# One packing of all tokens, nine tiles run early and thirty later, loads by a table, results scattered back per tile

**Trace summary.** The page is one execution under the profiler, slowest core; times in us unless marked ns, Lnnn a source line. Parts: engine busy times, 40 slices in busy tenths (PEclk is TensorE's granted clock), DMA queues, the critical chain, the costliest instruction groups (busy, mean ns, idle before and its releaser), DMA issues.

```text
span 165.9 us, 2982 instructions
## 1 busy us (share of the span) xinstructions
PE 110.8 (67%) x676; PEld 92.0 (55%) x676; DVE 97.7 (59%) x385; ACT 68.9 (42%) x170; POOL 87.4 (53%) x105
## 2 busy tenths in 40 slices
PE   2689726612187635999998999999998899710000
PEld 2669716501066523987877787788777689510000
DVE  2564999799728804585754585455468565355023
ACT  4117757223353135464544664564554465300000
POOL 8634647879877787772002772000003777757730
PEclk9999985555558997899999999999999999995555
DMA  3799997111421103243331554232331453464511
GB/s 84 220 374 416 400 430 321 39 34 34 128 93 49 47 32 101 86 149 95 100 94 49 144 130 109 69 100 74 95 99 48 127 139 103 111 156 107 120 33 63
DMA packets 21464, 21.57 MB, mean 130 GB/s; under 512 B 2299, under 2 KB 18376, under 8 KB 21192
## 3 DMA queue, kind: packets, MB, share of 16 engines
q1 hardware_dynamic: 19400, 17.18, 31.6%
q0 software_dynamic: 2048, 4.20, 9.7%
HBM read 11.28 MB, written 10.09 MB: 129 GB/s over the span
## 4 chain that ended last, share of the span: by engine, by line
PE 51%; POOL 16%; issue 15%; DMA 6%; DVE 4%; ACT 2%; SPq 2%; POOLq 1%; DVEq 0%; ACTq 0%
PE bank L996 14%; POOL x_sorted L401 10%; PE bank L975 7%; PE bank L978 7%; PE bank L987 7%; PE bank L976 7%; PE bank L963 5%; DMA x<-x_rows 4%; POOL w_raw L411 2%; POOL w L391 2%; DMA w_raw<-y_sorted,slots 2%; ACT xn L491 2%; PE bank L921 2%; POOL rstd L385 1%; PE bank L941 1%
## 5 line engine op out<-in xcount | busy, mean ns | idle before, releaser
L411 POOL DMA_INDIRECT w_raw<-y_sorted,slots x32 | 32.6, 1018 | 50.6 <-DMA y_sorted<-ob 41.8
L401 POOL DMA_INDIRECT x_sorted<-xn,slots x32 | 32.1, 1004 | 11.8 <-issue 8.8
L794 DVE TENSOR_TENSOR y<-bank,sg 128x256 f32<-128x256 f32 x53 | 21.8, 423 | 22.1 <-ACT sg L513 21.4
L513 ACT ACTIVATE sg<-bank 128x256 f32<-128x256 f32 x53 | 20.2, 384 | 34.9 <-PE bank L978 33.9
L996 PE MATMUL bank<-w,yT 128*128 x212 | 28.7, 277 | 1.2 <-DVE ob L802 0.7
L975 PE MATMUL bank<-w,xhT 128*128 x53 | 24.0, 452 | 4.7 <-ACT xhT L506 4.7
L996 PEld LDWEIGHTS bank<-w,yT 128*128 128x128 f32 x212 | 26.2, 193 | 1.6 <-issue 1.6
L978 PE MATMUL bank<-w,xlT 128*128 x53 | 21.7, 409 | 0.0
L976 PE MATMUL bank<-w,xhT 128*128 x53 | 21.6, 408 | 0.0
L963 PE MATMUL bank<-ident,xt 128*128 128x128 f32 x53 | 11.7, 300 | 11.0 <-DVE w L734 6.4
L802 DVE COPY ob<-bank 128x256 f32<-128x256 f32 (+1 forms) x28 | 11.5, 410 | 12.4 <-PE bank L996 12.0
(11 more groups left out here) (115 smaller groups left out, 150.3 us busy)
## 6 DMA issues: line engine op xcount, KB each, us to landing
xt<-x_sorted SPq DMA_DIRECT2D x25, 128.0 KB, 2.3
y_sorted<-ob SPq DMA_DIRECT2D x25, 128.0 KB, 1.9
w_raw<-w_cols SPq DMA_DIRECT2D x4, 512.0 KB, 8.4
x_sorted<-zeros SPq DMA_DIRECT2D x2, 960.0 KB, 13.3
x_sorted<-zeros SPq DMA_DIRECT2D x1, 1472.0 KB, 16.8
x<-x_rows SPq DMA_DIRECT2D x4, 256.0 KB, 6.9
xT<-x_cols SPq DMA_DIRECT2D x4, 256.0 KB, 7.0
w<-w_cols SPq DMA_DIRECT2D x1, 1024.0 KB, 13.7
```

Of the source, the lines that this page charges most:

```text
L401: nc.gpsimd.indirect_dma_start(out=x_sorted[g], out_offset=bass.IndirectOffsetOnAxis(ap=slots[:, b, i:i + 1], axis=0), in_=xn2[:, b * J + ...
L411: nc.gpsimd.indirect_dma_start(out=ga[:, b, i, :], out_offset=None, in_=y_sorted[g], in_offset=bass.IndirectOffsetOnAxis(ap=slots[:, b, i: ...
L513: nc.scalar.activation(sg[:, k % NSG, :], h_ps[k % 2][:, 0:F], ACT.Silu).then_inc(s_sg, 1)
L794: nc.vector.tensor_tensor(y[:, k % NY, :], h_ps[k % 2][:, F:2 * F], sg[:, k % NSG, :], ALU.mult).then_inc(s_y, 1)
```

**Starting point.**

- median of 3 runs: 167.71 us (166.88 to 168.81)
- the profiled execution: 167.6 us
- its span, first to last instruction: 165.9 us
- TensorE busy, weight loads beside it: 110.8 us (67%), 92.0 us (55%)
- VectorE, ACT, GpSimd busy: 97.7 us (59%), 68.9 us (42%), 87.4 us (53%)
- DMA: 21.57 MB, mean 130 GB/s
- chain of waits: PE 51%, POOL 16%, issue 15%, DMA 6%

**Task.**

```
x = x + xattn(layernorm(x), ctx)          # 77 keys a batch, one head, softmax
h = layernorm(x)
probs = softmax(h @ router_w.T)           # 8 experts
w, sel = top_k(probs, 2)                  # two experts a token
out[t] = sum over the two e: w_e * (w2[e] @ (up * silu(gate))),  [gate, up] = w1[e] @ h[t]
x = x + out
```

**Patch.**

- **One packing.** There are no groups of batches any more. Each expert has room for all 2048 tokens and one tile in `x_sorted` (CAP rows), so a row's place is known as soon as its batch is counted (`place`, in the place of `keep_ranks` and `pack`). The tiles are then not contiguous in memory: `tile_rows` works out a table of tile starts, ten VectorE instructions a group.
- **Tiles.** A first group has the nine tiles that are full after two batches whatever the routing (`first_tiles`); the second has the other 30 (`early_left`, `other_tiles`; 8 counts and 8 counts make 16 segments). 39 tiles in 5 + 15 pairs. In `other_tiles` and the `tile_rows` that it calls, two instructions work on 16 x 16 columns, five on 30 x 16, nine on at most 30.
- **Loads.** SyncE reads each tile's row into a register and issues one DMA a tile at that row. Eight DMAs of 128 rows of zeros (`fill_pads`) go behind each expert's last row, also at rows from a register; the three big fills are gone.
- **Way back.** A row of `x_sorted` has a 129th number, its place among the results (516 bytes a row); `find_homes` (VectorE) makes the index column, and GpSimd scatters each tile's result straight to `y_tok` (`send_back`; rows that hold no token are left out by the bounds check). SyncE then loads a batch's results with two plain DMAs (`load_results`); the gathers are gone.
- **Queues.** All eight w1 remainders are on VectorE. Batch 0 is normalised by VectorE, the others by ACT, each into two copies with their own 129th number. TensorE's attention of batch 3 and its count stand before the loop, and so do VectorE's tables. All engines run the loop group by group, so a group's pipeline drains before the next begins. The router's weights are worked out once for all batches; `combine(0)` and `combine(1)` stand at the last two pairs. NX is 6 instead of 4, NOB 10 instead of 4.

```diff
-    GROUPS = [[0], [1, 2], [3]]
-    NT = [(2 * T * len(g) + E * (P - 1)) // P for g in GROUPS]
+    EARLY = 2
+    MOST = E * (P - 1)
+    NT_FULL = -(-(EARLY * 2 * T - MOST) // P)
+    NT_ALL = (B * 2 * T + MOST) // P
+    NT_EARLY = (EARLY * 2 * T + MOST) // P
+    NSPARE = NT_ALL - B * 2 * T // P
+    NT = [NT_FULL, NT_ALL - NT_FULL]
...
+    W = D + 1
+    CAP = B * T + P
+    SPARE_ROW = E * CAP
+    ROWS = SPARE_ROW + NSPARE * P
+    NOWHERE = float(1 << 20)
+    SEG = 2 * E
...
+    NX = 6
+    NOB = 10
-    W1_POOL = 6
+    TANH_AT = PFIRST[1] + 1
+    EARLY_PAIRS = pair_of(NT_EARLY - 1) + 1
+    COMB_AT = {PAIRS - 2 + b: b for b in range(EARLY)}
...
-            def fill(g):
+            def fill_spare():
                 sp.wait_ge(s_zeros, 1)
+                sp.dma_start(x_sorted[SPARE_ROW:ROWS, :].rearrange("(p n) d -> p (n d)", n=NSPARE), zeros[:]
+                             ).then_inc(s_spare, 16)
+            def fill_pads():
+                sp.wait_ge(s_fillr, 1)
+                sp.wait_ge(s_zeros, 1)
+                for e in range(E):
+                    row = sp.value_load(fill_r[0:1, e:e + 1], ...)
+                    sp.dma_start(x_sorted[bass.ds(row, P), :], zeros[:, 0:W]).then_inc(s_pads, 16)
             def load_pair(q):
                 g = group_of_pair(q)
                 if q >= NX:
                     sp.wait_ge(s_xT_ps, q - NX + 1)
+                    sp.wait_ge(s_home, q - NX + 1)
+                for i, k in enumerate(tiles_of(q)):
+                    slot = g * NTMAX + k - FIRST[g]
+                    row = sp.value_load(tab_r[0:1, slot:slot + 1], min_val=0, max_val=ROWS - P)
+                    sp.dma_start(xt[:, q % NX, i, :], x_sorted[bass.ds(row, P), :]).then_inc(s_xt[q % NX], 16)
+            def load_results(b, q_end):
+                for i in range(NOB):
+                    sp.wait_ge(s_back[i], back(q_end, i))
+                for c in range(2):
+                    a = (c * N + b * J) * P
+                    sp.dma_start(ga[:, b, c * J:(c + 1) * J, :],
+                                 y_tok[a:a + J * P, :].rearrange("(j p) d -> p j d", p=P)).then_inc(s_ga[b], 16)
...
+            fill_spare()
+            sp.wait_ge(s_tabr, 1)
+            for b in range(EARLY):
+                sp.wait_ge(s_scat[b], 16 * 2 * J)
+            for q in range(NPAIR[0]):
+                load_pair(q)
+            fill_pads()
+            sp.wait_ge(s_tabr, 2)
+            sp.wait_ge(s_spare, 16)
+            sp.wait_ge(s_pads, 16 * E)
+            for b in range(EARLY, B):
+                sp.wait_ge(s_scat[b], 16 * 2 * J)
+            for q in range(NPAIR[0], PAIRS):
+                load_pair(q)
+            for b in range(EARLY):
+                load_results(b, EARLY_PAIRS)
+            for b in range(EARLY):
+                store_out(b)
+            for b in range(EARLY, B):
+                load_results(b, PAIRS)
+            for b in range(EARLY, B):
                 store_out(b)
...
+            def scatter(b, c, j0=0, j1=J):
+                pool.wait_ge(s_homes, 1)
                 pool.wait_ge(s_slots, b + 1)
+                for j in range(j0, j1):
+                    if b == 0:
+                        pool.wait_ge(s_xn_v, j + 1)
+                    else:
+                        pool.wait_ge(s_xn_a, (b - 1) * J + j + 1)
                     i = c * J + j
                     nc.gpsimd.indirect_dma_start(
+                        out=x_sorted, out_offset=bass.IndirectOffsetOnAxis(ap=slots[:, b, i:i + 1], axis=0),
+                        in_=xn2[:, b * J + j, c, :], in_offset=None,
+                        bounds_check=ROWS - 1).then_inc(s_scat[b], 16)
+            def send_back(q):
+                pool.wait_ge(s_ob, q + 1)
+                pool.wait_ge(s_home, q + 1)
+                for i, k in enumerate(tiles_of(q)):
+                    nc.gpsimd.indirect_dma_start(
+                        out=y_tok, out_offset=bass.IndirectOffsetOnAxis(ap=home[:, k:k + 1], axis=0),
+                        in_=ob[:, q % NOB, i, :], in_offset=None,
+                        bounds_check=2 * N * P - 1, oob_is_err=False).then_inc(s_back[q % NOB], 16)
...
             first_norm(0)
             first_norm(1)
             first_norm(2)
-            split_w1(0)
-            split_w1(1)
             second_norm(0)
-            split_w1(2)
             scatter(0, 0)
+            scatter(0, 1, 0, 2)
             second_norm(1)
             first_norm(3)
-            scatter(0, 1)
-            split_w1(3)
-            split_w1(4)
+            scatter(0, 1, 2, J)
+            scatter(1, 0)
             second_norm(2)
-            split_w1(5)
-            scatter(1, 0)
             scatter(1, 1)
-            scatter(2, 0)
             second_norm(3)
-            scatter(2, 1)
-            scatter(3, 0)
-            scatter(3, 1)
-            for b in range(B):
-                gather(b)
+            for b in range(2, B):
+                scatter(b, 0)
+                scatter(b, 1)
+            for q in range(PAIRS):
+                send_back(q)
...
             def normalise(b):
-                act.wait_ge(s_nb2, b + 1)
+                act.wait_ge(s_nb2, b)
                 act.wait_ge(s_rstd2, b + 1)
                 for n in range(b * J, (b + 1) * J):
+                    nc.scalar.activation(xn2[:, n, :, 0:D], x2[:, n, 0:D].unsqueeze(1).to_broadcast([P, 2, D]), ACT.Identity,
...
-            normalise(0)
...
+            def normalise(b):
+                dve.wait_ge(s_rstd2, b + 1)
+                for n in range(b * J, (b + 1) * J):
+                    nc.vector.tensor_scalar(xn2[:, n, :, 0:D], x2[:, n, 0:D].unsqueeze(1).to_broadcast([P, 2, D]), mv2[:, n, 0:1], rstd2[:, n:n + 1],
+                                            ALU.subtract, ALU.mult).then_inc(s_xn_v, 1)
+            def place(b):
+                dve.wait_ge(s_iota, 1)
+                if b >= 1:
+                    dve.wait_ge(s_row0, b)
+                nc.vector.tensor_tensor(slot_e[:, b, :, :], pos_of(b)[:, 0:J, :],
+                                        row0[:, b, :].unsqueeze(1).to_broadcast([P, J, E]), ALU.add).then_inc(s_slote, 1)
+                nc.vector.tensor_tensor(row0[:, b + 1, :], pos_of(b)[:, J, :], row0[:, b, :], ALU.add
+                                        ).then_inc(s_row0, 1)
+                dve.wait_ge(s_slote, b + 1)
+                nc.vector.tensor_tensor(slot_p[:, b, :, :, :], pick[:, b, :, 0:J, :],
+                                        slot_e[:, b, :, :].unsqueeze(1).to_broadcast([P, 2, J, E]),
+                                        ALU.mult).then_inc(s_slotp, 1)
+                dve.wait_ge(s_slotp, b + 1)
+                nc.vector.tensor_reduce(slots[:, b, :].rearrange("p (c j) -> p c j", c=2), slot_p[:, b, :, :, :],
+                                        AX.X, ALU.add).then_inc(s_slots, 1)
+            def tile_rows(g, n_of, r_of, m):
+                n = NT[g]
...
+            def first_tiles():
+                dve.wait_ge(s_row0, EARLY)
+                nc.vector.tensor_tensor(cnt_i[:], row0[:, EARLY, :], row0[:, 0, :], ALU.subtract).then_inc(s_early, 1)
+                dve.wait_ge(s_early, 1)
+                nc.vector.tensor_scalar(full[:], cnt_i[:], 7, None, ALU.logical_shift_right).then_inc(s_early, 1)
+                dve.wait_ge(s_early, 2)
+                tile_rows(0, full[:], row0[:, 0, :], E)
+                n = NT[0]
+                nc.vector.tensor_reduce(tab_e[:, 0:n], ge[:, 0, 0:n, 0:E], AX.X, ALU.add).then_inc(s_tabe, 1)
+            def early_left():
...
+            def other_tiles():
+                dve.wait_ge(s_row0, B)
+                nc.vector.tensor_copy(fill_r[:], row0[:, B, :]).then_inc(s_fillr, 1)
...
+                tile_rows(1, n_seg[:], r_seg[:], SEG)
+                n = NT[1]
...
+                nc.vector.tensor_reduce(tab_e[:, NTMAX:NTMAX + n], ge_w[:], AX.X, ALU.add).then_inc(s_tabe, 1)
...
+            def find_homes(q):
+                t = tiles_of(q)
+                n = len(t)
+                dve.wait_ge(s_xt[q % NX], loaded(q))
+                nc.vector.tensor_scalar(home[:, t[0]:t[0] + n], xt[:, q % NX, 0:n, D], NOWHERE, None, ALU.add
+                                        ).then_inc(s_home, 1)
...
+            normalise(0)
+            place(0)
+            split_w1(0)
             scores(2)
             score_max(2)
             attend(1)
             second_stats(1)
             select(1)
             first_stats(3)
-            keep_ranks(1)
-            tile_table(0)
+            place(1)
             norm_bias(1)
+            first_tiles()
             attend(2)
             second_stats(2)
             select(2)
             scores(3)
             score_max(3)
-            keep_ranks(2)
-            pack(1)
+            place(2)
             norm_bias(2)
+            split_w1(1)
+            split_w1(2)
+            split_w1(3)
+            split_w1(4)
+            attend(3)
+            second_stats(3)
```

(94 more changed lines are left out.)

377 lines of the change are left out of this document (135 added, 242 removed).

**Forecast.** The loop was taken as bound by TensorE, the tail by GpSimd's DMAs. From 167.6, 22.7 less work and 4.2 less tail, with 13.8 given back by later start, drain between groups and combines, gave 154.5; range 147.5 to 164.

**Effect.** Faster: a run takes 8.4% less time than it did.

The changed kernel took 153.38 us (median of 4 runs, 152.04 to 153.87), the kernel before 167.9 (median of 4); the ratio is 0.9159 with a 95% interval of [0.9117, 0.9201]. Some executions of most kernels here run 1 to 2% longer than the others; medians count them, ratios and their intervals do not. The prediction was 154.5 in a range of 147.5 to 164. The profiled execution took 153.87: a span of 151.7 and 2.2 around it.

A forecast was written before the change was run, and what follows sets the result against it.

The forecast's parts named there:

- 152.7 + 1.7: Whole kernel: forecast end of the span at 152.7 plus 1.7 around it, given as 154.5.
- the terms for the end of second_norm(1): GpSimd's norm that VectorE waits for, behind six scatters: 25.0 + 1.6 + 5 x 1.3 + 1.35, given as 34.0.
- Tiles: Loop: fourteen tiles fewer at half of 3.25 a pair make 22.7 less TensorE work.
- VectorE's walk: VectorE's queue before the loop, with two waits for GpSimd's norms: it reaches the first split_x at 61.1.
- What VectorE's splits cost GpSimd: Seven w1 splits beside scatters: 0.46 per two splits, 1.6 in all, so scatters end at 73; by the skill's rule up to 4.5.
- Scatters hidden: Start of the second group: scatters ending at 73 would allow 80.2, before the first group's end at 83.0.
- SyncE: Table loads: 1.0 a tile, between 0.72 and 1.8, with a landing of 2.3, so hidden behind TensorE's 3.25 a pair.
- the rival: SyncE's loads bind the second group: 1.5 to 1.8 a tile, up to 165, chance 0.08; over 1.9, slower, chance 0.08.
- Group 0 and its clock: First tile group: low clock makes the first two pairs 4.2 each; from 61.5 the group ends at 82.3.
- Combines in the last pairs: combine(0) and combine(1) in the last two pairs cost 0 to 1.0 each, 0.6 taken; last copy done at 137.2.
- The tail: After the last copy: GpSimd keeps pace, then scatters, loads, two combines and store take 15.5 where it was 19.7.
- 15 to 16 before the end: Sign to look for in the trace: the last result is copied 15 to 16 before the end.

The follow-up runs named there:

- run 1: The changed kernel with 14 tiles of zeros more (53 tiles, 9 + 44): 177.02 us, ratio 1.0513 to the kernel before.
- Run 6: The changed kernel with VectorE's last five table instructions moved behind the first split_x: 153.06 us, ratio 0.917.
- Run 2: The changed kernel with each tile's row read and tile loaded twice by SyncE, the second into an unread buffer: 182.41 us in one run.
- runs 7: The changed kernel with combine(0) and combine(1) moved behind the loop, beside the last scatters back: 154.16 us, ratio 0.921.
- run 9: The changed kernel with all combines only after every scatter back has landed, and SyncE's loads ahead of the stores: 152.32 us, ratio 0.9075.
- run 12: The changed kernel with five table instructions behind the first split_x and combines 0 and 1 only after the last scatter back has landed: ratio 0.9064.
- 10: The changed kernel with combine(0) and combine(1) two pairs earlier in the loop: 152.19 us, ratio 0.906.
- run 5: The changed kernel again, unedited, to see the spread: 154.27 us, ratio 0.9188.

**Why the prediction was right, point by point.**

The sum came out 0.6 above the profiled execution and 1.1 above the median, but not because every term was right, and that it is so near is in part luck: the second group started 2.75 earlier than forecast and its last copy came 0.4 sooner still, while the tail took 2.2 more and the time around the span 0.5 more. Two sums are slightly off as written: 152.7 + 1.7 is 154.4, and the terms for the end of second_norm(1) make 34.45, not 34.0.

- **Tiles: right.** 22.7 forecast, and 22.7 by run 1; with an interval of some 1.7 either way, and 1.3 of it VectorE's, that the figures agree to the digit is chance. The pair's price is 3.26 (3.25).
- **VectorE's walk: right in its structure, 1.3 long in its arithmetic.** First scatter 24.50 (25.0), norms 33.55 and 44.02 (34.0, 44.5): the two waits are there, of 3.06 and 2.51. From the second to split_x 15.3 passed, against 16.6: early_left took 0.7 instead of 1.4, as small instructions that wait for nothing start 0.07 to 0.1 apart, not 0.21; other_tiles 5.7 instead of 6.0. The 480-column price (0.64) was 0.65.
- **What VectorE's splits cost GpSimd: between the two prices.** Beside the seven splits, three scatters of 1.59, 1.36 and 1.59 are 1.6 over 0.97, and the two steps of a norm at 50.06 took 0.8 more: 2.4, where I took 1.6. Two more scatters, of 1.19 and 1.24, stand beside table instructions of 480 columns, which the prediction hadn't counted: 0.5. By the rule that the prediction weighed against it (the Trainium skill, "SBUF — State Buffer", "Who interferes with whom": each blocks the other for a whole instruction) the splits alone would have cost up to 4.5. The trace lies between.
- **Scatters hidden: right, barely.** They ended at 73.62 (73), SyncE's load followed at 75.73, so by estimate (one more issue of 1.02 and a landing of 1.9) the pair was in near 78.7, and TensorE got to it at 79.31. Run 6 shows the margin: 0.5.
- **SyncE: right.** 1.02 a tile (1.0), landing 1.9 (2.3). Run 2 shows where the rival would have begun.
- **Group 0 and its clock: over-priced.** Its products start at 0.79 and 0.63 where the later ones take 0.48 and 0.40, as forecast, but the pairs stand 3.43, 3.91, 3.12 and 3.08 apart (splits from 59.33 to 72.87), 13.5 instead of 14.9. The single-tile pair with its drain took 6.5 instead of 5.9, and the group 20.0 instead of 20.8.
- **Combines in the last pairs: near, but only half of their price.** The last copy ends 8.1 after the last pair's start instead of 8.7. In runs 7, 9 and 12, without combines there, it ends 7.2 after: so they cost the loop 0.9, where 1.2 was taken, and the drain was over-priced by 0.3. That they also hold up GpSimd, the sum didn't have.
- **The tail: the step that failed.** "send_back keeps pace before that: 39 x 1.3 = 51 fits into 71.5 to 140" compares averages. When the loop drains, results come as little as 1.86 apart and a pair of scatters needs 2.54, and combine(1) holds one scatter for 1.2 more. GpSimd ended 5.0 after the last copy instead of 3.1 (+1.95). In runs 9, 10 and 12, where no scatter is held at the end, it ends 4.4 after: so 1.3 of this is the pace of the drain, and 0.7 is what was left of the held scatter. That the pace is the cause of the 1.3 is read from run 9's rows; no run changed it. The other terms: landing 1.22 instead of 1.93 (-0.7), loads 3.74 to the first combine instead of 3.17 (+0.6), combines 4.75 instead of 4.4 (+0.35): 2.2 in all. So the sign "15 to 16 before the end" for the last copy didn't come; it was 17.7.

By the section of the Trainium skill named above, VectorE instructions with two SBUF inputs and GpSimd's reads of SBUF block each other. The trace agrees in part: combine's scalar_tensor_tensor reads both inputs from SBUF, and in the changed kernel and runs 7 and 10 the scatter beside combine(1) took 2.17 to 2.85. But the one beside combine(0) took 1.02 to 1.12, with the same instructions. The rule alone doesn't tell which; that stays open.

**What to carry to other kernels.**

Where a queue is "fast enough on average", compare its pace with that of its source at the end: when this pipeline drained, results came as little as 1.86 us apart instead of 3.26, and nothing behind them hid the rest. Price a moved instruction on the engine that it runs beside, not only on its own. And when two paths meet within 1 us, an edit to the later one is worth at most that margin (0.5 in run 6, of which nothing reached the end).

**What the runs showed of the hardware.**

A register load with a DMA at its address costs SyncE 1.02 us a tile, over nine loads and eight pads in a row. Scatters of 516-byte rows landed 2.5 after their start (median of 32), those of 512-byte rows in the kernel before 2.2 (median of 32). Plain loads of 256 KB, four in a row, landed in 3.8 (median of eight), stores of the same size in 2.5 (median of four). The granted clock of one profile (run 5) stood at 1.00, 2.4 GHz, over products that took as long as in another profile at 0.50, 1.2 GHz. After TensorE had waited 1.31 for rows in run 6, its clock fell to 0.53 and products took 0.63 instead of 0.40; after a wait of 1.28 in run 12 it stayed at 1.00. And the first scatter moved by 3 us between kernels that are alike up to it; why, stays open.
